# A three-layer graph attention kernel: masks kept as 1e30 or 0, row scores added on VectorE, the next W2 requested ahead of the z1 loads, and another order for the first two units

## The chip, the cores and the metric

The kernel runs on one core of one Trainium2 chip. The metric is the device time of one execution in microseconds. The kernel before takes 1298.38 us, the median of three runs (1298.05 to 1299.53). Engines are called by the names of the profile: PE is the matrix engine (TensorE; PEld its weight loads), DVE is VectorE, ACT is ScalarE, POOL is GpSimd, and SP is the sync engine, which here only issues DMAs. A name with a q (SPq, ACTq) is the instruction queue of that engine, where DMAs are issued.

## The reference, cut to what matters

Inputs are x [64, 128, 256] and adj [64, 128, 128]; there are three layers (L = 3). Each graph has 128 nodes, so a graph is one tile of 128 partitions.

```python
mask = adjacency_matrix.astype(jnp.float32) + jnp.eye(n, dtype=jnp.float32) > 0
x = node_features
for l in range(attn_w.shape[0]):
    si = x @ attn_w[l, :d]
    sj = x @ attn_w[l, d:]
    scores = si[:, :, None] + sj[:, None, :] + attn_b[l]
    scores = jnp.where(scores >= 0, scores, 0.2 * scores)
    scores = jnp.where(mask, scores, -jnp.inf)
    attn = jax.nn.softmax(scores, axis=-1)
    agg = jnp.einsum('bij,bjd->bid', attn, x)
    h = layernorm(x + agg, g1[l], beta1[l])
    ff = jax.nn.gelu(h @ W1[l] + b1[l], approximate=False) @ W2[l] + b2[l]
    x = layernorm(h + ff, g2[l], beta2[l])
```

The result is layernorm(x_input + x) over the features. Everything is float32; the kernel keeps that precision by splitting each operand of a product into a high and a low part and doing three products for one.

## The kernel before

**Units and steps.** Four graphs make a unit (G = 4), sixteen units a layer, so there are 48 units u = 0 to 47; u // 16 is the layer. The text calls the layers 0, 1 and 2. All engines run the same list of steps (run_steps, L272). In step t PE does the two products of the MLP of unit t (first_product eight times, c = 0 to 7, then second_product four times), the neighbour mix of unit t + 2 between c = 1 and c = 2 (mix_neighbours, L1212, the matmuls of L1187) and the transposes of the attention probabilities of unit t + 3 (transpose_probs, L1201) between the third and the fourth second_product. The other engines do what comes before and after these products, each in the order in which its step function lists it. There is no scheduler: each engine's order is written out by hand, and engines wait for each other on semaphores.

**DVE in a step** (L1085): add_mlp of the previous unit, then the low parts of the eight gelu tiles (act_low, L1001) with additions and statistics between them; then the scores of unit t + 3: masked_scores (L906) adds sj_rows, the column scores spread over all partitions, to offset; leaky_minimum takes the smaller of a score and 0.2 of it (L914) and the minimum over a row (L917). Scores are kept negated, so a blocked pair has a large positive value. Then a transpose of z1 in blocks (z_blocks, L979), the comparison of the adjacency (compare, L888), the dot products of unit t + 4 with the attention weights (token_dots, L863: four with wi_rows for the row scores si, four with wj_rows for the column scores sj), x_low (L929), h_low (L993, the low part of the normalised input of the next unit's MLP, needed by PE in L1260) and pt_low (L935). In layer 2 h_low stands ahead of x_low.

**POOL in a step** (L639): scale_residual (L607), the scales of the two normalisations (scales, L552 to L557, after the statistics of DVE), shift_residual (L614), in sixteen steps a piece of the next layer's weights (split_piece, L543 and L545), then offsets (L518), four instructions that make offset = 1e30 * blocked + neg_si for unit t + 4, and then scale_x and shift_x (L308, L313) of the previous unit, which wait for its normalised values from ACT (z2_done).

**ACT in a step** (L797): eight times gelu and high part (L755, L758), x_high, normalise1 (L707 into z, after POOL's scales), the softmax numerators (L693, after neg_max), h_high (L741, L747, after the DMA of z1), normalise2 (L707 into X), pt_high, and the table load for the next gelu (L762).

**SP in a step** (L446): it loads the mask of unit t + 4 from DRAM (load_mask, L342), or before step 12, while the masks are still being made, its adjacency; then turn_z (L387): store the block-transposed z1 and load it back with the features on the partitions; then spread_sj (L399): store the column scores and load them back, broadcast to all partitions; last the stores of weight pieces and masks. In the last step of a layer load_w1_halves and, behind all else, load_w2 bring the next layer's weights: load_w2 waits until the last product with the old W2 has ended. In the step after that PE waits for the new W2 ahead of the first second_product (L1271).

**The start.** The columns g1, beta1 and b1 come by seven DMAs of four-byte elements on ACT's queue, which also issues W1, five loads of parameter rows and W2 before ACT's first x_high. Units 0 and 1 go through the scores with PE's help (spread_scores); POOL splits W1 and W2 (L523, L525) between its other work. Step 0 has an order of its own (head).

## Time and profile before

| | before |
|---|---|
| median of three runs | 1298.38 us |
| profiled execution, its own time | 1298.82 us |
| its span | 1297.0 us |
| PE busy | 1201.4 us (93%) |
| PE weight loads busy | 1071.0 us (83%) |
| DVE busy | 1100.5 us (85%) |
| ACT busy | 1064.1 us (82%) |
| POOL busy | 907.0 us (70%) |
| mean granted PE clock | 0.979 of 2.4 GHz |

The span is the time from the first to the last instruction in the profile. A busy PE is one with matmuls in its pipeline; the profile gives each matmul its full latency, so two of them overlap. What PE loses is seen in the places where it stood idle, and in the time from one step to the next.

### The profile page before, as it was taken

The page shows a single profiled execution, that of the slowest core. Times are in us where ns is not written, and L with a number is a line of the kernel's source. Part 1 is how long each engine was busy: PE and PEld are TensorE (multiplying, and loading weights), DVE is VectorE, ACT ScalarE, POOL GpSimd, SP SyncE. Part 2 cuts the span into 40 slices and gives each one's busy share as a digit, 9 for nine tenths or more (in the row PEclk, how much of TensorE's full clock was granted, in tenths as well). Part 3 has the DMA queues.
Part 4 walks back from the last instruction along what each step waited for, and adds up shares of the span by engine and source line. Part 5 has one row for each costly group of instructions (what it writes and reads, how often), then busy time and mean ns, then how long its engine had stood idle before and what let it go on. Part 6 is the DMA issues. An engine that isn't in the chain of part 4 may idle for free.

```text
span 1297.0 us, 27566 instructions
## 1 busy us (share of the span) xinstructions
PE 1201.4 (93%) x7696; PEld 1071.0 (83%) x7696; DVE 1100.5 (85%) x2842; ACT 1064.1 (82%) x1915; POOL 907.0 (70%) x773
## 2 busy tenths in 40 slices
PE   1589999999999989999999999998999999999994
PEld 1478888888898879889888888987898888888884
DVE  4778998899898896898988988887898989989655
ACT  1578898898989896988988898897988888888862
POOL 3457676766646655767676466566599999999886
PEclk9689999999999999999999999998999999999997
DMA  8435333223222362231223122144223332333222
GB/s 240 130 131 164 122 122 113 75 89 97 76 74 66 95 209 72 83 98 66 82 88 92 66 66 66 51 146 135 78 82 105 112 109 91 101 106 101 86 76 67
DMA packets 124655, 130.66 MB, mean 101 GB/s; under 512 B 18608, under 2 KB 102832, under 8 KB 124592
## 3 DMA queue, kind: packets, MB, share of 16 engines
q1 hardware_dynamic: 117840, 125.83, 30.5%
q10 hardware_dynamic: 6752, 4.08, 1.2%
q8 instruction: 28, 0.46, 0.2%
q14 instruction: 35, 0.29, 0.1%
HBM read 83.51 MB, written 46.37 MB: 100 GB/s over the span
## 4 chain that ended last, share of the span: by engine, by line
PE 40%; DVE 21%; issue 14%; ACT 12%; POOL 5%; DMA 4%; ACTq 2%; DVEq 2%; SPq 1%; POOLq 0%
PE ps_hid L1256 18%; PE ps_hid L1260 11%; DVE neg_scores L906 6%; DVE dot_junk L863 4%; PE ps_mix L1187 3%; DVE neg_scores L914 3%; DVE ht_lo L993 3%; PE ps_mlp L1277 3%; PE ps_mlp L1278 2%; PE ps_mlp L1282 2%; ACT ps_hid L755 2%; ACT act_hi L758 2%; DMA w_lo<-w_parts 2%; ACT X L707 2%; ACT prob L693 2%
## 5 line engine op out<-in xcount | busy, mean ns | idle before, releaser
L1277 PE MATMUL ps_mlp<-w_hi,act_hi 128*128 128x256 f32 x1536 | 377.1, 284 | 10.1 <-DMA w_lo<-w_parts 10.1
L1278 PE MATMUL ps_mlp<-w_lo,act_hi 128*128 128x256 f32 x1536 | 372.9, 281 | 0.0
L1001 DVE TENSOR_TENSOR act_lo<-ps_hid,act_hi 128x512 fp32r<-128x512 f32 x384 | 261.8, 682 | 104.3 <-ACT act_hi L758 102.0
L755 ACT ACTIVATE ps_hid<-ps_hid,b_cols 128x512 f32<-128x512 f32 x384 | 253.3, 660 | 61.0 <-PE ps_hid L1260 40.8
L1277 PEld LDWEIGHTS ps_mlp<-w_hi,act_hi 128*128 128x128 f32 x1536 | 291.4, 190 | 13.1 <-DMA w_lo<-w_parts 11.0
L518 POOL TENSOR_SCALAR offset<-blocked,neg_si 128x128 f32<-128x128 f32 x192 | 141.3, 736 | 217.8 <-DVE neg_si L874 181.3
L1278 PEld LDWEIGHTS ps_mlp<-w_lo,act_hi 128*128 128x128 f32 x1536 | 291.7, 190 | 2.0
L1260 PE MATMUL ps_hid<-ht_lo,w_hi 128*128 128x512 f32 x768 | 244.9, 400 | 12.1 <-DVE ht_lo L993 12.0
L1256 PE MATMUL ps_hid<-ht_hi,w_hi 128*128 128x512 f32 x768 | 247.5, 403 | 9.3 <-DVE act_lo L1001 7.2
L1256 PE MATMUL ps_hid<-ht_hi,w_lo 128*128 128x512 f32 x768 | 242.5, 397 | 0.0
L758 ACT ACTIVATE act_hi<-ps_hid 128x512 fp32r<-128x512 f32 x384 | 229.8, 598 | 12.2
L1282 PE MATMUL ps_mlp<-w_hi,act_lo 128*128 128x256 f32 x1536 | 211.8, 280 | 0.0
L1282 PEld LDWEIGHTS ps_mlp<-w_hi,act_lo 128*128 128x128 f32 x1536 | 194.5, 189 | 0.0
L1260 PEld LDWEIGHTS ps_hid<-ht_lo,w_hi 128*128 128x128 f32 x768 | 142.8, 189 | 56.5 <-DVE ht_lo L993 23.8
L1256 PEld LDWEIGHTS ps_hid<-ht_hi,w_lo 128*128 128x128 f32 x768 | 145.1, 189 | 35.2
L1256 PEld LDWEIGHTS ps_hid<-ht_hi,w_hi 128*128 128x128 f32 x768 | 134.1, 189 | 47.2 <-DVE act_lo L1001 22.7
L959 DVE BATCH_NORM_STATS2 stats<-res 128x6 f32<-128x256 f32 x384 | 142.1, 413 | 0.0
L707 ACT ACTIVATE z<-res,scratch 128x256 f32<-128x256 f32 x192 | 99.9, 592 | 38.3 <-POOL scratch L557 37.0
L614 POOL TENSOR_TENSOR X<-X,c_rows 128x1024 f32 (+1 forms) x48 | 117.5, 2449 | 0.2
L313 POOL TENSOR_TENSOR X<-X,beta_rows 128x1024 f32 (+1 forms) x46 | 110.8, 2408 | 7.4 <-POOL X L308 6.5
L607 POOL TENSOR_TENSOR X<-z,g_rows 128x1024 f32 (+1 forms) x48 | 115.5, 2407 | 0.2
L308 POOL TENSOR_TENSOR X<-X,g_rows 128x1024 f32 (+1 forms) x46 | 110.8, 2408 | 6.5 <-ACT X L707 3.0
(78 smaller groups left out, 2001.0 us busy)
## 6 DMA issues: line engine op xcount, KB each, us to landing
z_parts<-res SPq DMA_DIRECT2D x47, 512.0 KB, 2.6
zt_raw<-z_parts SPq DMA_DIRECT2D x188, 128.0 KB, 2.9
sj_rows<-sj_parts SPq DMA_DIRECT2D x46, 256.0 KB, 5.2
blocked<-masks SPq DMA_DIRECT2D x32, 256.0 KB, 4.8
w_raw<-in_x_dram SPq DMA_DIRECT2D x15, 512.0 KB, 3.5
out_dram<-w_raw SPq DMA_DIRECT2D x15, 512.0 KB, 3.1
X<-in_x_dram SPq DMA_DIRECT2D x5, 1024.0 KB, 7.6
masks<-blocked SPq DMA_DIRECT2D x16, 256.0 KB, 5.1
```

Of the source, the lines that this page charges most:

```text
L518: pool.tensor_scalar(offset[:, b * N:(b + 1) * N], blocked[:, b * N:(b + 1) * N], MASKED, neg_si[:, b:b + 1], ALU.mult, ALU.add).then_inc( ...
L614: pool.tensor_tensor(by_graph(xg(u)), by_graph(xg(u)), rows4(c1_rows, u), ALU.add).then_inc(q_step, 1)
L707: act.activation(dst(b), src(b), ACT.Identity, bias=scratch[:, 3, first + b:first + b + 1], scale=scratch[:, 1, first + b:first + b + 1]). ...
L755: act.activation(ps_hid[c % 3][:, :], ps_hid[c % 3][:, :], ACT.Gelu, bias=col(b1_cols, u, c)).then_inc(gelu_done, 1)
L758: act.activation(act_hi[:, c, :], ps_hid[c % 3][:, :], ACT.Copy).then_inc(act_hi_done, 1)
L959: dve.bn_stats(stats[:, b, :], src(b)).then_inc(stats_done, 1)
L1001: dve.tensor_tensor(act_lo[:, c, :], ps_hid[c % 3][:, :], act_hi[:, c, :].bitcast(F32), ALU.subtract).then_inc(act_lo_done, 1)
L1256: pe.matmul(dst, w[:, k, cols], moving(ht_hi, k), start=(n + k == 0), stop=False)
L1260: last = pe.matmul(dst, w1_hi[:, k, cols], moving(ht_lo, k), start=False, stop=(k == KD - 1))
L1277: pe.matmul(dst, act_hi[:, c, tok], w2_hi[:, c, :], start=(c == 0), stop=False)
L1278: pe.matmul(dst, act_hi[:, c, tok], w2_lo[:, c, :], start=False, stop=False)
L1282: last = pe.matmul(dst, act_lo[:, c, tok], w2_hi[:, c, :], start=False, stop=(c == KF - 1))
```

## The change

The mask tile blocked now holds 1e30 or 0 instead of 1 or 0: compare is one scalar_tensor_tensor with a tile far (1e30, 0 on the diagonal). offset and the instructions that made it on POOL are gone; masked_scores is now four scalar_tensor_tensor on DVE, one for each graph, which add the column scores, the row score of the partition and the mask. The mask is loaded from DRAM straight into what masked_scores reads, later in SP's step. shift_residual stands ahead of scales, except in layer 2. load_w2 stands ahead of the z1 loads, and load_raw behind the mask's load. The columns come as rows by three DMAs and are transposed by PE. The DMAs of the start are spread differently over SP and ACT, and start and step 0 have a new order on all engines; x_low of units 1 to 3 moves to POOL there.

```diff
-            def turn_z(u):
+            def store_z(u):
                 if not (isinstance(u, int) and u == 1):
                     hold(sp, zt_in, 16 * C * (u - 1))
                 sp.wait_ge(z1_blocks_done, u)
                 sp.dma_start(z_parts, res1[:, :]).then_inc(z1_stored, 16)
+            def load_zt(u):
                 hold(sp, z1_stored, 16 * u)
                 hold(sp, ht_lo_done, u)
                 quarters = z_parts.rearrange("(a s) (c n) -> c s a n", a=C, c=C)
...
             def start():
...
                 load_x(0, 1, x_in[0])
...
                 load_adj(0)
                 load_x(1, 1, x_in[1])
+                load_adj(1)
+                first = 0
+                for src in (b1, g1, beta1):
...
                 load_x(2, 2, x_in[2])
+                for tile, src in ((g1_rows, g1), (c1_rows, beta1), (b2_rows, b2)):
+                    sp.dma_start(tile[:, :, :], rows_of(src)).then_inc(rows_in, 16)
                 store_mask(0)
-                sp.wait_ge(rows_in, 16 * N_ROWS)
-                sp.wait_ge(w2_in, 16)
-                store_mask(1)
                 sp.wait_ge(adj_landed, 16)
                 load_adj(2)
-                attn_rows(1, L, x_in[3])
+                spread_sj(2)
+                store_mask(1)
+                sp.wait_ge(adj_second_in, 16)
+                load_adj(3)
+                for tile, src in ((g2_rows, g2), (beta2_rows, beta2)):
+                    sp.dma_start(tile[:, :, :], rows_of(src)).then_inc(rows_in, 16)
+                store_mask(2)
+            def first_step():
...
                 load_x(4, 4, x_in[3])
-                spread_sj(2)
                 sp.wait_ge(adj_landed, 32)
-                load_adj(3)
-                store_mask(2)
+                load_adj(4)
+                spread_sj(3)
+                store_z(1)
+                load_zt(1)
                 store_mask(3)
-                spread_sj(3)
+                store_z(2)
+                spread_sj(4)
+                load_zt(2)
+                load_raw(1)
+                store_mask(4)
                 sp.wait_ge(adj_landed, 48)
...
+                if dots and not known:
                     load_adj(t + 4)
-                if raw is not None and not head:
-                    load_raw(raw)
...
                 if mix:
-                    turn_z(t + 2)
+                    store_z(t + 2)
...
+                if last_of is not None:
+                    load_w2(last_of + 1)
+                if mix:
+                    load_zt(t + 2)
                 if dots:
                     spread_sj(t + 4)
+                if dots and known:
+                    load_mask(t + 4)
                 if piece is not None:
                     store_piece(*piece)
+                if raw is not None:
+                    load_raw(raw)
...
-            def offsets(u, known=False):
...
-                for b in range(G):
-                    pool.tensor_scalar(offset[:, b * N:(b + 1) * N], blocked[:, b * N:(b + 1) * N], MASKED,
-                                       neg_si[:, b:b + 1], ALU.mult, ALU.add).then_inc(offset_done, 1)
+            def x_low(u):
+                pool.wait_ge(x_hi_done, u + 1)
+                pool.wait_ge(mix_mm, 2 * u)
+                pool.tensor_tensor(x_lo[:, :], xg(u), x_hi[:, :].bitcast(F32), ALU.subtract).then_inc(x_lo_done, 1)
...
-                offsets(0)
                 split_w1()
-                offsets(1)
                 scales(0, close=False)
-                offsets(2)
+                x_low(1)
                 pool.wait_ge(rows_in, 16 * N_ROWS)
                 pool.tensor_tensor(c1_rows[:, :, :], c1_rows[:, :, :], b2_rows[:, :, :], ALU.add).then_inc(c1_done, 1)
                 scale_residual(0)
                 split_w2()
+            def first_step():
+                scales(1, close=False)
+                x_low(2)
+                shift_residual(0)
+                scale_residual(1)
+                scales(2, close=False)
+                x_low(3)
+                shift_residual(1)
             def step(t, dots=True, scores=True, mix=True, mlp=True, close=True, out=False,
-                if head:
-                    scales(1, close=False)
-                    shift_residual(0)
-                    offsets(3)
...
+                if ahead and not add:
+                    shift_residual(t + 1)
                 if mix or close:
                     scales(t + 2, mix, close)
-                if ahead:
+                if ahead and add:
                     shift_residual(t + 1)
                 if out:
                     normalise3(t - 2)
                 if piece is not None:
                     split_piece(*piece)
-                if dots:
-                    offsets(t + 4, known)
                 if before_last:
...
             def start():
...
+                for tile, src in ((wj_rows, attn_w[0:1, D:2 * D]), (wi_rows, attn_w[0:1, 0:D])):
+                    act.dma_start(tile[:, 0:1, :], src.rearrange("(o l) d -> o l d", o=1).broadcast_to([P, 1, D])
+                                  ).then_inc(attn_in, 16)
+                act.dma_start(bias_attn[:, :], attn_b.rearrange("(o l) -> o l", o=1).broadcast_to([P, L])
+                              ).then_inc(attn_in, 16)
                 act.dma_start(w1_raw[:, :, :], W1[0, :, :].rearrange("(k p) f -> p k f", p=P)).then_inc(w1_in, 16)
-                for l in range(L):
-                    column(b1_cols[:, l, :], b1[l, :].rearrange("(k p) -> p k", p=P))
                 act.wait_ge(ident_done, 4)
...
-                dve.tensor_tensor(by_graph(blocked[:, :]), by_graph(adj_second[:, :] if second else adj_in[:, :]),
-                                  neg_ident[:, :].unsqueeze(1).broadcast_to([P, G, N]), ALU.is_le
-                                  ).then_inc(blocked_done, 1)
-            def masked_scores(u):
+                dve.scalar_tensor_tensor(by_graph(blocked[:, :]), by_graph(adj_second[:, :] if second else adj_in[:, :]),
+                                         0.0, far[:, :].unsqueeze(1).broadcast_to([P, G, N]), ALU.is_le, ALU.mult
+                                         ).then_inc(blocked_done, 1)
...
+            def masked_scores(u, kept=False):
                 first = isinstance(u, int) and u < 2
                 if first:
                     dve.wait_ge(scores_mm, u + 1)
                 else:
                     dve.wait_ge(sj_in, 16 * (u - 1))
-                dve.wait_ge(offset_done, G * u + G)
+                if kept:
+                    dve.wait_ge(mask_in, 16 * (u - NG + 1))
+                else:
+                    dve.wait_ge(blocked_done, u + 1)
+                hold(dve, neg_si_done, u + 1)
                 need(dve, prob_done, G * u)
-                if first:
-                    dve.tensor_tensor(neg_scores[:, :], ps_scores[:, :], offset[:, :], ALU.add
-                                      ).then_inc(neg_scores_done, 1)
-                else:
-                    dve.tensor_tensor(neg_scores[:, :].rearrange("p (b a r) -> p b a r", b=G, a=C),
-                                      sj_rows[:, :].rearrange("p (a b r) -> p b a r", b=G, a=C),
-                                      offset[:, :].rearrange("p (b a r) -> p b a r", b=G, a=C), ALU.add
-                                      ).then_inc(neg_scores_done, 1)
+                for b in range(G):
+                    tok = slice(b * N, (b + 1) * N)
+                    if first:
+                        last = dve.scalar_tensor_tensor(neg_scores[:, tok], ps_scores[:, tok], neg_si[:, b:b + 1],
+                                                        blocked[:, tok], ALU.add, ALU.add)
+                    else:
+                        last = dve.scalar_tensor_tensor(neg_scores[:, tok].rearrange("p (a r) -> p a r", a=C),
+                                                        sj_rows[:, :].rearrange("p (a b r) -> p b a r", b=G, a=C)[:, b],
+                                                        neg_si[:, b:b + 1],
+                                                        blocked[:, tok].rearrange("p (a r) -> p a r", a=C),
+                                                        ALU.add, ALU.add)
+                last.then_inc(neg_scores_done, 1)
...
-                token_dots(0)
+                source_dots(0, 0)
+                own_dots(0, G)
+                own_scores(0, G)
+                source_dots(1, 0)
                 compare(0)
                 masked_scores(0)
                 leaky_minimum(0)
                 x_low(0)
+                own_dots(1, G)
+                own_scores(1, G)
                 invert_sums(0)
                 pt_low(0)
-                token_dots(1)
-                compare(1)
+                source_dots(2, 0)
                 add_mix(0, 0)
                 add_mix(0, 1)
                 statistics1(0)
                 aggregate1(0)
+                compare(1)
                 masked_scores(1)
                 leaky_minimum(1)
-                token_dots(2)
+                own_dots(2, G)
+                own_scores(2, G)
                 compare(2)
-                x_low(1)
-                first_h_low()
-                invert_sums(1)
-                pt_low(1)
                 masked_scores(2)
                 leaky_minimum(2)
+                source_dots(3, 0)
+                invert_sums(1)
+                first_h_low()
+                pt_low(1)
+            def first_step():
+                act_low(0, 0)
+                add_mix(1, 0)
+                add_mix(1, 1)
+                act_low(0, 1)
+                statistics1(1)
+                aggregate1(1)
...
```

Where SP's queue stands in the last step of layer 0. Before, from the store of z1 to the loads of the raw weights of layer 2:

```order
L391 DMA z_parts<-res 128x1024
L396 DMA zt_raw<-z_parts 32x4x256 x4
L402 DMA sj_parts<-sj_blocks 128x32
L405 DMA sj_rows<-sj_parts 128x4x128
L383 DMA w_hi<-w_parts 128x4x512
L383 DMA w_lo<-w_parts 128x4x512
L346 DMA blocked<-masks 128x512
L356 DMA w_raw<-in_L_gnn_W_dram 128x2x1024
L357 DMA w_raw<-in_L_gnn_W_dram 128x8x256
```

And the same place now:

```order
L399 DMA z_parts<-res 128x1024
L391 DMA w_hi<-w_parts 128x4x512
L391 DMA w_lo<-w_parts 128x4x512
L407 DMA zt_raw<-z_parts 32x4x256 x4
L413 DMA sj_parts<-sj_blocks 128x32
L417 DMA sj_rows<-sj_parts 128x4x128
L354 DMA blocked<-masks 128x512
```

The two W2 loads have moved from behind the column scores' round trip to the first place behind the store of z1; the raw weights follow one unit later.

POOL in a step with a weight piece (the loop of steps 2 to 4), before. ISA and REGISTER_ALU rows are waits and register work:

```order
L607 TENSOR_TENSOR X<-z,g_rows 128x1024
L562 ISA
L565 ISA
L263 REGISTER_ALU
L552 TENSOR_SCALAR scratch<-moments 128x8
L553 TENSOR_SCALAR scratch<-moments 128x8
L554 REGISTER_ALU
L555 TENSOR_TENSOR scratch<-scratch,minus_half 128x8
L556 REGISTER_ALU
L557 TENSOR_TENSOR scratch<-scratch 128x8
L263 ISA
L614 TENSOR_TENSOR X<-X,c_rows 128x1024
```

Now, the same stretch:

```order
L620 TENSOR_TENSOR X<-z,g_rows 128x1024
L266 ISA
L627 TENSOR_TENSOR X<-X,c_rows 128x1024
L575 ISA
L578 ISA
L266 REGISTER_ALU
L565 TENSOR_SCALAR scratch<-moments 128x8
L566 TENSOR_SCALAR scratch<-moments 128x8
L567 REGISTER_ALU
L568 TENSOR_TENSOR scratch<-scratch,minus_half 128x8
L569 REGISTER_ALU
L570 TENSOR_TENSOR scratch<-scratch 128x8
```

The addition of c_rows has gone from behind the scales to ahead of them.

DVE from its first dot product to the first row minimum, before:

```order
L863 SCALAR_TENSOR_TENSOR dot_junk,si_raw<-X,wi_rows 128x256 x4
L863 SCALAR_TENSOR_TENSOR dot_junk,neg_sj<-X,wj_rows 128x256 x4
L874 TENSOR_SCALAR neg_si<-si_raw,bias_attn 128x4
L888 TENSOR_TENSOR blocked<-adj_in,neg_ident 128x512
L903 TENSOR_TENSOR neg_scores<-ps_scores,offset 128x512
L914 SCALAR_TENSOR_TENSOR neg_scores<-neg_scores 128x512
L917 TENSOR_REDUCE neg_max<-neg_scores 128x4
```

And now:

```order
L866 SCALAR_TENSOR_TENSOR dot_junk,first_neg_sj<-X,wj_rows 128x256 x4
L866 SCALAR_TENSOR_TENSOR dot_junk,si_raw<-X,wi_rows 128x256 x4
L896 TENSOR_SCALAR neg_si<-si_raw,bias_attn 128x4
L866 SCALAR_TENSOR_TENSOR dot_junk,first_neg_sj<-X,wj_rows 128x256 x4
L912 SCALAR_TENSOR_TENSOR blocked<-adj_in,far 128x512
L933 SCALAR_TENSOR_TENSOR neg_scores<-ps_scores,neg_si,blocked 128x128 x4
L946 SCALAR_TENSOR_TENSOR neg_scores<-neg_scores 128x512
L949 TENSOR_REDUCE neg_max<-neg_scores 128x4
```

The column scores of unit 0 come first and those of unit 1 are done before the comparison; the single addition of 512 elements has become four of 128.

## Rows read from the trace of the kernel before

**Rows 1.** Timeline of PE, first mix matmul of some steps: start us, us, engine, line.
```profile
90.72 0.28 PE L1187 MATMUL ps_mix<-x_hi,pt_hi 128*128 128x256 f32 x1
...
293.24 0.29 PE L1187 MATMUL ps_mix<-x_hi,pt_hi 128*128 128x256 f32 x1
...
466.79 0.28 PE L1187 MATMUL ps_mix<-x_hi,pt_hi 128*128 128x256 f32 x1
...
499.23 0.28 PE L1187 MATMUL ps_mix<-x_hi,pt_hi 128*128 128x256 f32 x1
...
523.62 0.28 PE L1187 MATMUL ps_mix<-x_hi,pt_hi 128*128 128x256 f32 x1
...
725.12 0.29 PE L1187 MATMUL ps_mix<-x_hi,pt_hi 128*128 128x256 f32 x1
...
874.17 0.28 PE L1187 MATMUL ps_mix<-x_hi,pt_hi 128*128 128x256 f32 x1
...
905.54 0.28 PE L1187 MATMUL ps_mix<-x_hi,pt_hi 128*128 128x256 f32 x1
...
1211.77 0.28 PE L1187 MATMUL ps_mix<-x_hi,pt_hi 128*128 128x256 f32 x1
```
**Rows 2.** Timeline of one step with a weight piece, layer 0, all engines.
```profile
203.13 2.40 POOL L614 TENSOR_TENSOR X<-X,c_rows 128x1024 f32 x1
203.85 2.24 DVE L906 TENSOR_TENSOR neg_scores<-sj_rows,offset 128x512 f32<-128x512 f32 x1
...
212.00 2.07 ACT L707 ACTIVATE X<-res,scratch 128x256 f32 x4
...
212.88 3.49 POOL L518 TENSOR_SCALAR offset<-blocked,neg_si 128x128 f32<-128x128 f32 x4 [4.63 <-DVE neg_si L874]
...
213.89 1.30 DVE L993 TENSOR_TENSOR ht_lo<-zt_raw,ht_hi 128x1024 fp32r<-128x1024 f32 x1
...
215.25 0.73 PE L1260 MATMUL ps_hid<-ht_lo,w_hi 128*128 128x512 f32 x2 [0.68 <-DVE ht_lo L993]
```
**Rows 3.** The masked addition over the whole span: ns min/median/max, first and last start.
```profile
L906 DVE TENSOR_TENSOR neg_scores<-sj_rows,offset x46: 655/2238/3339, 49.2 to 1199.1; 128x512 f32<-128x512 f32 x46
```
**Rows 4.** Groups of instructions: line, engine, operation, shapes, count, busy us, mean ns.
```profile
L863 DVE SCALAR_TENSOR_TENSOR dot_junk<-X,wj_rows 128x256 f32<-128x256 f32 x192 | 71.8, 428 | 0.0
...
L545 POOL TENSOR_TENSOR w_raw<-w_raw,piece_hi 128x512 f32 (+1 forms) x16 | 24.3, 1521 | 2.9 <-POOL piece_hi L543 2.7
```
**Rows 5.** Timeline of two neighbouring steps of layer 2.
```profile
1019.35 2.79 DVE L914 SCALAR_TENSOR_TENSOR neg_scores<-neg_scores 128x512 f32<-128x512 f32 x1
...
1045.79 2.08 ACT L707 ACTIVATE z<-res,scratch 128x256 f32<-128x256 f32 x4 [2.66 <-POOL scratch L557]
```
**Rows 6.** Timeline of SP and PE at the first layer switch.
```profile
463.99 0.40 PE L1256 MATMUL ps_hid<-ht_hi,w_hi 128*128 128x512 f32 x1
...
464.78 1.76 SPq L396 DMA_DIRECT2D zt_raw<-z_parts  x4
...
470.52 0.51 SPq L383 DMA_DIRECT2D w_hi<-w_parts  x1
...
482.42 0.58 PE L1277 MATMUL ps_mlp<-w_hi,act_hi 128*128 128x256 f32 x1 [5.45 <-DMA w_lo<-w_parts]
```
**Rows 7.** Busy time by window: stretch, its length, engines' busy us, granted clock, DMA share, GB/s.
```profile
480.00:485.00 5.00, 2.58 (x12) 2.58 (x13) 4.93 (x13) 4.09 (x12) 0.42 (x1) 0.54 1.04 391
```
**Rows 8.** Timeline of the start, all engines.
```profile
20.84 1.06 ACT L684 ACTIVATE x_hi<-X 128x1024 fp32r<-128x1024 f32 x1 [4.94 <-issue]
...
42.72 1.19 PE L1256 MATMUL ps_hid<-ht_hi,w_hi 128*128 128x512 f32 x2 [1.86 <-ACT ht_hi L733]
...
47.44 4.52 POOL L525 TENSOR_TENSOR w_lo<-w_raw,w_hi 128x2048 fp32r<-128x2048 f32 x1
...
49.17 3.34 DVE L906 TENSOR_TENSOR neg_scores<-sj_rows,offset 128x512 f32<-128x512 f32 x1 [4.68 <-DMA sj_rows<-sj_parts]
...
72.24 0.58 PE L1187 MATMUL ps_mix<-x_hi,pt_hi 128*128 128x256 f32 x1 [4.05 <-DVE pt_lo L935]
```

313 lines of the change are left out of this document (162 added, 151 removed).

## The prediction

> **What bounds the kernel now.** I read the shares of busy time first, then PE's waits, then the times at which PE begins one fixed piece of work in each step, and last a single step with all engines side by side. The busy shares say that PE is the fullest engine but not what the distance to a full PE consists of. The step starts do. The shortest step of the trace runs from 499.23 to 523.62, 24.39 us [rows 1], and I take that as what PE needs when nothing holds it up. From 90.72 to 1211.77 there are 44 steps; at 24.39 each they would take 1073.2 us and they take 1121.0. The 47.9 us of excess lie as follows [rows 1]: 7.4 in the 8 steps up to 293.24 and 2.8 in the 7 up to 466.79 (layer 0); 8.0 in the switch to layer 1 (466.79 to 499.23); 6.4 in the 8 steps from 523.62 to 725.12 and 2.7 in the 6 up to 874.17 (layer 1); 7.0 in the second switch (to 905.54); 13.6 in the 12 steps of layer 2 up to 1211.77. What lies ahead of 90.72 is the start.
>
> In layers 0 and 1 PE waits in each step for the low part of the next unit's input. One step shows the reason [rows 2]. DVE reaches the masked addition at 203.85 and needs 2.24 us for it, while the median is 2.24 and the shortest 0.66 [rows 3]. POOL's two-input addition (L614) started at 203.13 and ended at 205.53; DVE's ended 0.56 later. So a DVE instruction with two SBUF inputs that comes up during such a POOL instruction stands until that one is done, and 1.6 us of every such step are this. From there on DVE works without a pause to the low part at 213.89 to 215.19, and PE, which wanted it about 0.8 earlier, waits at 215.25.
>
> **The scores: one addition of 512 becomes four of 128.** No row shows a 128-element scalar_tensor_tensor from SBUF. From below, a quarter of the 0.655 [rows 3] each, together 0.66; from above, a 256-element one with its accumulator takes 0.43 [rows 4], together 1.7. I take 0.25 each, 1.0 in all, as the elements halve and something fixed stays. The 1e30 mask costs DVE nothing: the comparison stays one two-input instruction. The Trainium skill, page "VectorE: DVE Perf Modes", section on the TRN2 errata, speaks against splitting: a large tile pays the fixed SBUF latency once, many small tiles pay it each. With its 58 cycles plus one per element at 0.96 GHz the four would take 0.78 us and the one 0.59, an estimate that charges the split 0.2 us; with it in place of my 0.35 the saving of a step would be 0.15 us larger. Rows 3 show how little that is: from 0.66 to 2.24 us the same form differs by its place alone.
>
> That place changes. shift_residual now comes ahead of scales, so L614 is over long before the scores: POOL's offsets go (four, 3.49 us with DVE beside them, begun at 212.88 [rows 2]), scale_x no longer waits for them but for ACT's normalised values, ready at 214.07 [rows 2], and all POOL work up to the scales moves some 2 us earlier; the added 2.4 us ahead of the scales fit, as the scales wait for DVE's statistics anyway.
>
> In steps without a weight piece POOL is then idle at the scores: DVE saves 2.24 less 1.0, 1.2 us, which is more than the 0.4 to 0.5 us of excess such a step has. So the 2.8 + 2.7 go, 5.5 us.
>
> In the 16 steps with a piece, split_piece moves into L614's old place, and its subtraction L545 takes 1.52 us [rows 4], behind a cast. In layer 0 it begins in the midst of the four additions, in layer 1 behind them but in front of the leaky minimum. Either way I estimate that DVE stands about 1 us again, most of L545's 1.52. I give layer 0 0.2 of its 0.9 a step back (1.6), layer 1 0.5 of its 0.8 (4.0). Layers 0 and 1 together: 11 us; between 3 (DVE at the upper price and locked each time) and 19.3 (all of it).
>
> **Layer 2.** shift_residual stays behind the scales here, so the lock stays: the leaky minimum at 1019.35 took 2.79 behind L614 [rows 5]. What goes is POOL's 3 us of offsets, and with them ACT's wait for the scales, 2.66 us at 1045.79 [rows 5]. The next limit is the row minimum, which stays behind L614: I estimate that it comes 0.5 to 1.4 us earlier (what four additions spare at 0.43 each, and what they spare at 0.25 each with some of ACT's wait). The mean step of layer 2 is 25.5 (24.39 and 13.6 / 12) and becomes about 24.9. 12 steps at 0.65 give 8 us (4 to 13.6).
>
> **W2 ahead of z1.** W2 is requested at 470.52, behind the z1 loads of 464.78 and the round trip of the column scores, and PE stands 5.45 us until 482.42 [rows 6]. The request needs only the end of the old layer's last product, and PE began the next unit right behind that, at 463.99 [rows 6]; two first products of 1.4 us follow up to the mix at 466.79 [rows 1]. That is 6 us earlier; the same transfer time gives a landing at 476.3 against PE's need at 476.97, and the broadcast of column scores no longer runs in front of it. The switch costs 8.0 of which only 5.45 is the wait: PE's clock was granted at 0.54 after it, the level of 1.2 GHz [rows 7], and that goes with the wait. What is late next: z1 and the column scores queue behind 2 MB of weights. z1 is read only for the next unit's input, most of a step later; the column scores land about when DVE wants them, and DVE has the slack that PE's floor leaves. 14.5 of the 15.0; at least 10.
>
> **The start.** Three things hold it. ACT begins at 20.84 although unit 0 is long there, 4.94 us of it being DMA issue [rows 8]; these DMAs are now fewer and mostly on SP. The scores of unit 2 wait 4.68 us for their column scores and then 3.34 instead of 0.66 behind POOL's W2 split, which began at 47.44 [rows 8]; now sj of unit 2 goes out before the first mix is added. And the mix of unit 2 is 4.05 us late, at 72.24. First: the first product of step 0 moves from 42.72 to about 37.5. ACT could gain more, but the W1 split (as long as the 4.52 of W2's) now falls on unit 0's leaky minimum. Second: from 42.72 to 72.24 are 29.5 us for 8 first products at 1.4, a mix at 1.4 and transposes, 13 at full clock; of the 16.5 over that I take 10 back. Together 15 us; 5 if only the first part comes, 21 with all of it. The Trainium skill, page "DMA: Bandwidth & Descriptors", section "Issuing engines are not separate DMA queues", says that spreading DMAs over issuing engines saves only sequencer time, usually small. By it the first part would be near nothing and the start would give 10; the row has 4.94 us of just that time on ACT's path, and I go by the row.
>
> **The sum.** 15 + 14.5 + 11 + 8 = 48.5 off the profiled execution's own 1298.8 us gives 1250.3. The median of three is 0.4 below that execution, so 1250.
>
> **The rivals.**
> A, the start gives 5 or less: the new order puts several waits on data (the raw columns by three DMAs and a transpose, rows on SP behind x) in front of the same engines, and DVE's list is now so full that PE finds its next input no earlier. For it: DVE's first two units hold all the old work. Against: the waits named above are for things now asked for earlier. 1260 to 1262.
> B, the lock moves to the low part in layer 0's piece steps. scale_x, with two inputs and the size of L614's 2.40 [rows 2], used to wait for offsets until DVE was past h_low; now it starts when ACT's normalised values are ready. Both chains hang on the row minimum: h_low began at 213.89, ACT's values were ready at 214.07 [rows 2], so h_low keeps its lead by 0.2 us or a little more. If scale_x comes first, h_low ends some 1.4 later than before. 8 steps at 1.6 over my forecast: 1263.
> C, the slower one: the same in all 29 steps of layers 0 and 1. It decides where ACT reaches z2 before DVE reaches h_low; in steps without a piece ACT has its table load to do before the softmax, which speaks against. 29 steps at 1.4 are 41 us lost; with the start, the switches and layer 2 (37.5) gained and the 11 not: 1302. The Trainium skill, page "Advanced Engine Details and Errata", section "VectorE Performance Modes", says that the second Vector SBUF port is shared with GpSimd and that the two block each other. The trace agrees: L906 stood 1.6 us behind L614 [rows 2].
> D, DVE is the bound whatever I do: four additions at 0.43, each with its lock, give nothing in layers 0 and 1 and half in layer 2: 1265.
>
> **How the numbers follow.** Forecast 0.62, with its own range 1236 to 1262; A 0.13; B 0.09; C 0.05; D 0.11. What a measurement of this kernel can tell from no change is 0.2%, 2.6 us. All cases but C are faster; with something for mistakes of the working: faster 0.92, same 0.02, slower 0.06. The range: all best ends together are 69 us, 1229, all worst 22, 1276, and neither set comes together often; 1232 to 1270 leaves out C, and the tails of the others.
>
> **What would show it.** Step starts of 24.4 in steps without a piece, 25.1 in layer 0's with one; masked additions of 0.2 to 0.3 us, no L614 beside them; no wait for w_lo and no clock of 0.54 after the switches; layer 2 at 24.9 with no ACT wait for scales over 0.5; first product of step 0 near 37.5 and the mix of unit 3 near 76 instead of 90.72. The low part of the input standing over 1.3 us behind a scale_x would show B or C. It is wrong if PE waits for z1 or for column scores behind W2, or if the steps of layer 0 stay at 25.3.

## The result: 1279.65 us, 1.4% faster and not the 3.7% forecast, and the profile after

| | before | after |
|---|---|---|
| median of the first comparison | 1298.4 us | 1279.65 us |
| runs | 1298.05 to 1299.53 | 1278.30 to 1284.37 |
| ratio to before, 95% interval | | 0.9861 (0.9833 to 0.9888) |
| the same in a second comparison | 1296.84 us | 1281.53 us, ratio 0.9881 (0.9856 to 0.9905) |
| profiled execution, its own time | 1298.82 us | 1278.30 us |
| its span | 1297.0 us | 1276.2 us |
| DVE busy | 1100.5 us | 1108.2 us |
| POOL busy | 907.0 us | 753.9 us |

The forecast was 1250 with a range of 1232 to 1270. The direction was right, the size was not, and the range did not hold the time.

PE's step starts in the changed kernel (timeline of PE, first mix matmul of some steps; start us, us) answer [rows 1]:

```profile
100.26 0.58 PE L1237 MATMUL ps_mix<-x_hi,pt_hi 128*128 128x256 f32 x1 [1.93 <-DVE pt_lo L967]
128.14 0.27 PE L1237 MATMUL ps_mix<-x_hi,pt_hi 128*128 128x256 f32 x1
302.19 0.27 PE L1237 MATMUL ps_mix<-x_hi,pt_hi 128*128 128x256 f32 x1
472.24 0.28 PE L1237 MATMUL ps_mix<-x_hi,pt_hi 128*128 128x256 f32 x1
497.53 0.28 PE L1237 MATMUL ps_mix<-x_hi,pt_hi 128*128 128x256 f32 x1
718.87 0.28 PE L1237 MATMUL ps_mix<-x_hi,pt_hi 128*128 128x256 f32 x1
864.60 0.28 PE L1237 MATMUL ps_mix<-x_hi,pt_hi 128*128 128x256 f32 x1
890.47 0.27 PE L1237 MATMUL ps_mix<-x_hi,pt_hi 128*128 128x256 f32 x1
1191.62 0.28 PE L1237 MATMUL ps_mix<-x_hi,pt_hi 128*128 128x256 f32 x1
```

Set beside those of before, stretch by stretch (us; the mix of unit 4 began at 115.80 before):

| stretch | before | after | change | forecast |
|---|---|---|---|---|
| start, to the mix of unit 4 | 115.80 | 128.14 | +12.3 | -15 |
| rest of layer 0 | 350.99 | 344.10 | -6.9 | -11 for layers 0 and 1 |
| first switch | 32.44 | 25.29 | -7.2 | -14.5 for both |
| layer 1 | 374.94 | 367.07 | -7.9 | |
| second switch | 31.37 | 25.87 | -5.5 | |
| layer 2, to the last row | 306.23 | 301.15 | -5.1 | -8 |
| what is left of the span | 85.2 | 84.6 | -0.6 | |

The last six lines give 33.2 of the 33.5 that the forecast put on them. That the two sums meet is partly luck: layers 0 and 1 gave 3.8 more than forecast, the switches 1.8 and layer 2 2.9 less. The first line is the miss, 27 us wide. There DVE stood beside POOL, which means that one of its instructions took far longer than its usual time and ended only when POOL's had ended (timeline of the start, DVE, POOL, ACT and PE, and the busy time of one window with the granted clock as the third number from the end):

```profile
10.56 0.42 DVE L866 SCALAR_TENSOR_TENSOR dot_junk<-X,wj_rows 128x256 f32<-128x256 f32 x1 [9.54 <-DMA bias_attn<-in_L_gnn_attn_b_dram]
...
16.19 4.54 POOL L538 TENSOR_TENSOR w_lo<-w_raw,w_hi 128x2048 fp32r<-128x2048 f32 x1
16.31 4.70 DVE L866 SCALAR_TENSOR_TENSOR dot_junk<-X,wj_rows 128x256 f32<-128x256 f32 x1
24.34 0.40 ACT L709 ACTIVATE prob<-neg_scores,neg_max 128x128 f32<-128x128 f32 x1 [16.21 <-DVE neg_max L949]
...
41.81 6.50 DVE L936 SCALAR_TENSOR_TENSOR neg_scores<-sj_rows,neg_si,blocked 128x128 f32<-128x128 f32 x4
43.85 2.42 POOL L620 TENSOR_TENSOR X<-z,g_rows 128x1024 f32<-128x1024 f32 x1
48.26 4.49 POOL L538 TENSOR_TENSOR w_lo<-w_raw,w_hi 128x2048 fp32r<-128x2048 f32 x1
48.34 4.95 DVE L946 SCALAR_TENSOR_TENSOR neg_scores<-neg_scores 128x512 f32<-128x512 f32 x1
55.62 1.19 DVE L1016 TENSOR_TENSOR ht_lo<-ps_mix,ht_hi 128x1024 fp32r<-128x1024 f32 x1
56.86 1.22 PE L1310 MATMUL ps_hid<-ht_lo,w_hi 128*128 128x512 f32 x2 [10.79 <-DVE ht_lo L1016]
...
90.91 2.52 POOL L620 TENSOR_TENSOR X<-z,g_rows 128x1024 f32<-128x1024 f32 x1
91.16 3.35 DVE L1025 TENSOR_TENSOR ht_lo<-zt_raw,ht_hi 128x1024 fp32r<-128x1024 f32 x1
94.56 1.22 PE L1310 MATMUL ps_hid<-ht_lo,w_hi 128*128 128x512 f32 x2 [5.29 <-DVE ht_lo L1025]
94.50:100.00 5.50, 3.78 (x8) 2.48 (x8) 5.46 (x14) 2.52 (x4) 2.23 (x1) 0.50 0.00 0
```

ACT is early now, as the change intended: where DMA issue kept it until 20.84 [rows 8], it now waits for DVE's row minimum from 8.1 to 24.34. DVE has that one late because it begins at 10.56 (8.57 before), when the attention bias has landed, and because two dot products of unit 1, now ahead of the scores of unit 0, stand 2.10 and 4.70 us beside the W1 split. At 41.81 the scores of unit 2, now ahead of the first low part of the input, stand behind scale_residual(0) and the W2 split: 11.45 us where free ones take 1.13 + 0.69. PE stands 10.79 us for the low part that follows them.

Those 10.79 us are not what makes the start longer than before, because the kernel before lost as much in the same stretch, in waits of 6.61 us for the probabilities of unit 2 and 4.05 for its mix [rows 8]; from the first mix to that of unit 2 it took 46.2 us, the changed kernel 46.4 (timeline of PE in the kernel before):

```profile
55.70 1.12 PE L1209 MATMUL ps_scores<-ident,prob 128*128 128x128 f32 x4 [6.61 <-ACT prob L693]
```

At the first mixes of units 0, 2, 3 and 4 the changed kernel is 2.5, 2.7, 9.5 and 12.3 us behind the one before (28.56 against 26.02, 74.93 against 72.24, then the rows above). So 6.8 of the 12.3 are lost between the mixes of units 2 and 3. There POOL's x_low of unit 3, shift_residual(0) and scale_residual(1), from 85.84 to 93.43, meet two dot products of DVE (2.64 and 2.56 us) and the low part (3.35), and PE waits 5.29 and 1.93 us. Its clock is then granted at 0.50, the level of 1.2 GHz, until 106, which falls into the stretch that loses the next 2.8. The 10.79 us are why the gain that was forecast for step 0 did not come.

In the steps the additions look as forecast (timeline of DVE, POOL, PE and ACT in layers 0 and 2):

```profile
214.68 2.17 DVE L936 SCALAR_TENSOR_TENSOR neg_scores<-sj_rows,neg_si,blocked 128x128 f32<-128x128 f32 x4
214.78 1.40 POOL L558 TENSOR_TENSOR w_raw<-w_raw,piece_hi 128x512 f32 x1 [0.20 <-POOL piece_hi L556]
...
362.73 1.13 DVE L936 SCALAR_TENSOR_TENSOR neg_scores<-sj_rows,neg_si,blocked 128x128 f32<-128x128 f32 x4
...
1052.69 2.40 POOL L627 TENSOR_TENSOR X<-X,c_rows 128x1024 f32 x1
1053.44 2.60 DVE L936 SCALAR_TENSOR_TENSOR neg_scores<-sj_rows,neg_si,blocked 128x128 f32<-128x128 f32 x4
1052.88 2.09 ACT L723 ACTIVATE z<-res,scratch 128x256 f32<-128x256 f32 x4 [0.38 <-POOL scratch L570]
1057.51 0.40 ACT L709 ACTIVATE prob<-neg_scores,neg_max 128x128 f32<-128x128 f32 x1 [1.24 <-DVE neg_max L949]
```

The four additions take 1.13 us alone, 2.17 where the split of a weight piece meets them and 2.60 behind shift_residual in layer 2. Before it was 2.24 nearly everywhere [rows 2, 3]. At the switch W2 is requested ahead of the rest, PE has no wait for it, and what is late next is the mask (timeline of SP and DVE):

```profile
469.63 0.37 SPq L391 DMA_DIRECT2D w_hi<-w_parts  x1
...
480.67 0.38 SPq L417 DMA_DIRECT2D sj_rows<-sj_parts  x1
481.14 0.46 SPq L354 DMA_DIRECT2D blocked<-masks  x1
...
486.36 1.14 DVE L936 SCALAR_TENSOR_TENSOR neg_scores<-sj_rows,neg_si,blocked 128x128 f32<-128x128 f32 x4 [2.08 <-DMA blocked<-masks]
```

### The profile page after: what moved, and what is told of

The parts are those of the page before. It is cut to its first block, busy times and chain, and to the rows that moved or that the text cites. A ratio compares the mean times of both kernels' runs of the same rounds, so it can differ in the third digit from the quotient of the medians.

```text
span 1276.2 us, 27240 instructions
## 1 busy us (share of the span) xinstructions
PE 1193.7 (94%) x7697; PEld 1068.6 (84%) x7697; DVE 1108.2 (87%) x2983; ACT 1065.5 (83%) x1916; POOL 753.9 (59%) x584
## 4 chain that ended last, share of the span: by engine, by line
PE 63%; DVE 15%; issue 7%; ACT 7%; DMA 2%; DVEq 1%; POOL 1%; SPq 1%; ACTq 0%; POOLq 0%
PE ps_hid L1306 23%; PE ps_hid L1310 12%; PE ps_mlp L1327 8%; PE ps_mlp L1332 8%; PE ps_mlp L1328 8%; DVE neg_scores L936 4%; PE ps_mix L1237 4%; DVE dot_junk L866 2%; DVE neg_scores L946 2%; ACT X L723 1%; ACT ps_hid L771 1%; ACT act_hi L774 1%; DMA sj_parts<-sj_blocks 1%; DVE ht_lo L1025 1%; ACT zt_raw L757 1%
## 5 line engine op out<-in xcount | busy, mean ns | idle before, releaser
L1327 PE MATMUL ps_mlp<-w_hi,act_hi 128*128 128x256 f32 x1536 | 372.7, 282 | 0.0
L1328 PE MATMUL ps_mlp<-w_lo,act_hi 128*128 128x256 f32 x1536 | 368.4, 279 | 0.0
L1033 DVE TENSOR_TENSOR act_lo<-ps_hid,act_hi 128x512 fp32r<-128x512 f32 x384 | 262.3, 683 | 110.4 <-ACT act_hi L774 108.7
L312 POOL TENSOR_TENSOR X<-X,g_rows 128x1024 f32 (+1 forms) x46 | 120.5, 2619 | 345.7 <-ACT X L723 345.7
L771 ACT ACTIVATE ps_hid<-ps_hid,cols 128x512 f32<-128x512 f32 x384 | 253.5, 660 | 70.0 <-PE ps_hid L1310 48.6
L991 DVE BATCH_NORM_STATS2 stats<-res 128x6 f32<-128x256 f32 x384 | 142.2, 413 | 0.0
L709 ACT ACTIVATE prob<-neg_scores,neg_max 128x128 f32<-128x128 f32 x192 | 74.9, 391 | 62.4 <-DVE neg_max L949 50.8
L627 POOL TENSOR_TENSOR X<-X,c_rows 128x1024 f32 (+1 forms) x48 | 116.2, 2420 | 5.7 <-POOL X L620 5.0
L620 POOL TENSOR_TENSOR X<-z,g_rows 128x1024 f32 (+1 forms) x48 | 116.0, 2417 | 0.0
```

Source lines behind the costliest of these rows:

```text
L312: eng.tensor_tensor(by_graph(xg(u)), by_graph(xg(u)), rows4(g2_rows, u), ALU.mult).then_inc(x_step, 1)
L620: pool.tensor_tensor(by_graph(xg(u)), by_graph(z1[:, :]), rows4(g1_rows, u), ALU.mult).then_inc(q_step, 1)
L627: pool.tensor_tensor(by_graph(xg(u)), by_graph(xg(u)), rows4(c1_rows, u), ALU.add).then_inc(q_step, 1)
L771: act.activation(ps_hid[c % 3][:, :], ps_hid[c % 3][:, :], ACT.Gelu, bias=col(b1_cols, u, c)).then_inc(gelu_done, 1)
L991: dve.bn_stats(stats[:, b, :], src(b)).then_inc(stats_done, 1)
L1033: dve.tensor_tensor(act_lo[:, c, :], ps_hid[c % 3][:, :], act_hi[:, c, :].bitcast(F32), ALU.subtract).then_inc(act_lo_done, 1)
```

## The experiments

All kernels but the last two are made from the changed one, before_shift and old_start from the kernel before. Each ratio is to the kernel before on the same chip; its median was 1298.4 us in the first comparison and 1296.8 to 1297.0 in the later ones, and the changed kernel's own runs lie between 1277.16 and 1288.43. So a difference of two or three us from its 1279.65 says little by itself, and the readings below rest on the rows. Line numbers shift by a few with each edit.

**hold_w2: POOL's W2 split held back.**

```diff
                 x_low(1)
+                pool.wait_ge(neg_max_done, 3)
                 pool.wait_ge(rows_in, 16 * N_ROWS)
```

> The changed kernel, with one wait more on POOL in the start: the addition of the c rows, scale_residual of unit 0 and the W2 split begin only when DVE has the row minimum of unit 2. Theory L (a DVE instruction with two SBUF inputs stands behind POOL's): the masked additions of unit 2 take 1.1 us instead of 6.50 and their leaky minimum 0.7 instead of 4.95, the first low part of the input begins near 47 us instead of 55.62, PE's wait of 10.79 us for it falls to 2 or 3, and the kernel takes 1272 us, 7 to 8 less than the 1279.65 of the changed kernel. Theory O (DVE's list ahead of that low part is simply too long): the four additions shrink but the wait stays above 8 us, and the time is within 2 us of 1279.65. Should POOL be too late with W2, PE waits for W2's low part ahead of the first second product, which stands near 75 us; by L the split ends near 55.

1275.45 us, ratio 0.9839 (0.9820 to 0.9858). Its start (DVE, POOL and PE):

```profile
42.03 1.14 DVE L937 SCALAR_TENSOR_TENSOR neg_scores<-sj_rows,neg_si,blocked 128x128 f32<-128x128 f32 x4
43.20 0.69 DVE L947 SCALAR_TENSOR_TENSOR neg_scores<-neg_scores 128x512 f32<-128x512 f32 x1
...
46.59 2.52 POOL L620 TENSOR_TENSOR X<-z,g_rows 128x1024 f32<-128x1024 f32 x1
46.84 2.55 DVE L867 SCALAR_TENSOR_TENSOR dot_junk<-X,wj_rows 128x256 f32<-128x256 f32 x1
...
52.90 1.22 PE L1311 MATMUL ps_hid<-ht_lo,w_hi 128*128 128x512 f32 x2 [7.48 <-DVE ht_lo L1017]
```

The additions and the minimum are free (1.14, 0.69), which shows the cause of the 11.45 us. But the held block falls on the four dot products that come next; three of them stand 2.0 to 2.6 us, and PE's wait falls to 7.48 and not to 2 or 3. The mix of unit 4 begins at 123.04, 5.1 us earlier than in the changed kernel. Theory L holds for the instruction and had the sum wrong: a POOL block held back takes the next two-input instructions instead.

**h_first: DVE's order alone.**

```diff
                 compare(2)
+                invert_sums(1)
+                first_h_low()
+                pt_low(1)
                 masked_scores(2)
                 leaky_minimum(2)
                 source_dots(3, 0)
-                invert_sums(1)
-                first_h_low()
-                pt_low(1)
```

> The changed kernel, with DVE's order alone changed in the start: the first low part of the input (L1016) and the low part of the probabilities of unit 1 stand ahead of the scores of unit 2. Theory L (the lock): PE's wait of 10.79 us for the low part shrinks to about 1, since an operation that reads PSUM doesn't stand behind POOL; but the scores of unit 2 still stand 9.6 us beside the W2 split, and PE waits some 6 to 8 us for their probabilities after its third first product. Gain 2 to 5 us: 1276. Theory O (the order alone is the cause): the whole 9 us come back, 1270.

1276.98 us, ratio 0.9847 (0.9831 to 0.9864), as L said (timeline of DVE, POOL and PE):

```profile
44.24 1.23 DVE L1016 TENSOR_TENSOR ht_lo<-ps_mix,ht_hi 128x1024 fp32r<-128x1024 f32 x1 [2.12 <-ACT ht_hi L749]
44.61 2.39 POOL L620 TENSOR_TENSOR X<-z,g_rows 128x1024 f32<-128x1024 f32 x1
45.98 7.98 DVE L936 SCALAR_TENSOR_TENSOR neg_scores<-sj_rows,neg_si,blocked 128x128 f32<-128x128 f32 x4
...
57.14 1.12 PE L1259 MATMUL ps_scores<-ident,prob 128*128 128x128 f32 x4 [6.67 <-ACT prob L709]
```

The low part, with one input in PSUM, ran its usual 1.23 us beside POOL; the additions, both inputs in SBUF, stood again, 7.98 us. Order alone moves PE's wait to the next thing it needs; the mix of unit 4 comes 1.5 us earlier (126.62).

**w2_old: W2 requested last again.**

```diff
-                if last_of is not None:
-                    load_w2(last_of + 1)
                 if mix:
                     load_zt(t + 2)
                 if dots:
                     spread_sj(t + 4)
+                if last_of is not None:
+                    load_w2(last_of + 1)
```

> The changed kernel with load_w2 back behind the z1 loads and the column scores, as before. If the early request is what shortened the switches: step times at the two switches go from 25.3 and 25.9 back to 32.4 and 31.4, with PE waits of about 5.5 us for the low part of W2 and a granted clock near 0.54 behind them; 12.6 us more than the changed kernel, 1292. If the new order of SP's queue (masks behind the column scores) had already removed the wait: under 4 us more.

1285.73 us, ratio 0.9925 (0.9896 to 0.9954). The switches take 30.7 and 29.8, 9.4 us more than in the changed kernel; the two steps behind each give 1.4 of it back, so that the net is 8.0 and not 12.6. The mechanism is there (PE, then busy time by window with the granted clock as the third number from the end):

```profile
484.52 0.58 PE L1327 MATMUL ps_mlp<-w_hi,act_hi 128*128 128x256 f32 x1 [3.81 <-DMA w_lo<-w_parts]
484.00:490.00 6.00, 5.48 (x26) 5.48 (x27) 4.74 (x14) 3.48 (x10) 0.00 (x0) 0.52 0.05 21
```

3.81 us of waiting instead of 5.45 [rows 6], and the clock at the level of 1.2 GHz behind it. Of the 12.7 us that the two switches themselves gained, 3.3 do not come from the early W2.

**shift_old: shift_residual behind the scales again.**

```diff
-                if ahead and not add:
-                    shift_residual(t + 1)
                 if mix or close:
                     scales(t + 2, mix, close)
-                if ahead and add:
+                if ahead:
                     shift_residual(t + 1)
```

> The changed kernel with shift_residual behind the scales in all steps, as before; the four additions and the missing offsets stay. If the place of shift_residual is what the steps of layers 0 and 1 gained: the four additions take about 2.6 us in each of the 29 steps instead of 1.13 or 2.17, steps with a piece take 25.3 instead of 24.86 (layer 0), those without one 24.6 to 24.9 instead of 24.29; together some 8 to 12 us more, 1289. If the missing offsets and the shorter form were the gain: less than 3 us more.

1314.68 us, ratio 1.0142 (1.0122 to 1.0161): 35 us slower than the changed kernel and 18 slower than the one before. The sign was right and the size far off. One step with a piece (POOL and DVE):

```profile
215.94 2.42 POOL L627 TENSOR_TENSOR X<-X,c_rows 128x1024 f32 x1
216.69 3.99 DVE L934 SCALAR_TENSOR_TENSOR neg_scores<-sj_rows,neg_si,blocked 128x128 f32<-128x128 f32 x4
219.17 1.36 POOL L558 TENSOR_TENSOR w_raw<-w_raw,piece_hi 128x512 f32 x1 [0.20 <-POOL piece_hi L556]
```

One instruction stands once, at its start: 2.24 [rows 3]. Four in a row can stand at each of their borders: the first behind L627, a later one behind the split of the weight piece, 3.99 together. Steps with a piece take 26.7, those without 25.3. So with shift_residual in its old place the rest of the change makes the kernel slower than before. That the split into four is the reason is argued from these rows: they take 1.75 us longer than the one instruction did, and the steps with a piece are 1.3 us longer than before. No run has the split alone.

**start_new: another start.** Its expectation describes it; the core of the diff:

```diff
+                pool.wait_ge(x_lo_done, 1)
                 split_w1()
                 scales(0, close=False)
+                pool.wait_ge(neg_max_done, 3)
                 x_low(1)
...
                 scales(2, close=False)
+                pool.wait_ge(ht_lo_done, 2)
                 x_low(3)
```

> The changed kernel with another start. POOL holds the W1 split until DVE has the low part of x of unit 0, and holds its low part of x of unit 1, the c rows, scale_residual(0) and the W2 split until DVE has the row minimum of unit 2, and its low part of x of unit 3 until DVE has the second low part of the input. DVE does the scores of unit 0 and its mix ahead of the dot products of units 1 and 2, and no dot product stands ahead of the first low part of the input. Theory L (the lock costs what the start lost): row minimum of unit 0 near 18 us instead of 24.2, first mix near 23 instead of 28.6, the first low part of the input near 42 instead of 55.6, the mix of unit 4 near 112 instead of 126 to 128; the kernel takes 1265 us. Rival (the lock only moves on to the next instructions of DVE, as behind the held W2 split): less than 6 us gained, 1275.

1272.86 us, ratio 0.9819 (0.9803 to 0.9836). In the trace the first mix begins at 21.20 (28.56), the first low part at 42.74 (55.62), the mix of unit 3 at 87.27 (100.26). Then the gain shrinks: PE waits 5.30 us for the mix of unit 3 and 5.25 for the low part of the input of unit 2, and the mix of unit 4 is at 121.25, not 112. The second wait begins with an adjacency that lands 1.98 us late, the case that after_again and raw_late take up. Of 14.7 us expected, 6.8 came.

**x_dve: the low parts of x of units 1 to 3 on DVE.**

```diff
-                x_low(1)
...
-                x_low(2)
...
-                x_low(3)
+                x_low(1)
                 pt_low(1)
...
+                x_low(2)
                 pt_low(2)
...
+                x_low(3)
                 pt_low(3)
```

(The removed lines are POOL's, the added ones DVE's.)

> The changed kernel with the low parts of x of units 1 to 3 back on DVE (3 times 1.2 us). If POOL's x_low was what DVE stood behind there (2.1 us at a dot product, 2.0 at neg_si, 2.2 at a dot product): 2 to 3 us gained, 1277. If those stands were hidden beside the waits that follow: DVE is only fuller, 1 to 3 us lost, 1281.

1277.13 us, ratio 0.9848 (0.9831 to 0.9864), as expected if DVE stood behind POOL's x_low. The difference of 2.5 us from the changed kernel's median lies within the spread of that kernel's own runs, though, so the run alone settles little.

**mask_first: the mask ahead of the column scores.**

```diff
                     load_zt(t + 2)
-                if dots:
-                    spread_sj(t + 4)
                 if dots and known:
                     load_mask(t + 4)
+                if dots:
+                    spread_sj(t + 4)
```

> The changed kernel with the mask's load ahead of the column scores' round trip in SP's list (steps 12 on). At the two switches DVE waited 4.7 us in all for the mask, whose load now stands behind W2, z1 and the column scores. If that wait is the rest of what the switches cost (25.3 and 25.9 with two steps of 24.7 behind each): 2 to 3 us less than the changed kernel, 1277. If the column scores are as late as the mask: no change, 1279.6.

1285.60 us, ratio 0.9905 (0.9887 to 0.9922). The switches show nothing gained: the four steps from the first switch on took 100.1 (99.4 in the changed kernel), those from the second 99.1 (99.9). The column scores are as late as the mask. The time is longer for a reason that has nothing to do with the edit, step 1, below.

**shift_l2: shift_residual ahead of the scales in layer 2 too.**

```diff
-                if ahead and not add:
+                if ahead:
                     shift_residual(t + 1)
                 if mix or close:
                     scales(t + 2, mix, close)
-                if ahead and add:
-                    shift_residual(t + 1)
```

> The changed kernel with shift_residual ahead of the scales in layer 2 as well. The four additions take 1.1 us instead of 2.6. But POOL has no slack there: its scales began 0.86 us after scale_residual had ended, so with 2.4 us more ahead they start 1.6 us later, ACT's normalise 1.6 later, and the softmax 0.4 later although its row minimum is 1.5 earlier. If ACT's path through the scales decides: steps of 25.6 instead of 25.25, 4 us more, 1284. If the row minimum decides: steps of 24.6, 8 us less, 1272.

1284.94 us, ratio 0.9898 (0.9869 to 0.9928); 6 us of that is again step 1. The last eight steps of layer 2 took 25.68 instead of 25.25, close to the 25.6 that ACT's path through the scales gave; the first four were shorter by 0.9 together, and layer 2 took 2.7 us more in all, not 4 (DVE and ACT in one step):

```profile
1059.69 1.11 DVE L934 SCALAR_TENSOR_TENSOR neg_scores<-sj_rows,neg_si,blocked 128x128 f32<-128x128 f32 x4
1060.80 2.08 ACT L721 ACTIVATE z<-res,scratch 128x256 f32<-128x256 f32 x4 [2.03 <-POOL scratch L570]
```

The additions are free, and ACT waits 2.03 us for the scales instead of the 0.38 at 1052.88 in the changed kernel.

**after_again and raw_late: step 1.** The first is the changed kernel itself, the second this:

```diff
                 load_zt(2)
-                load_raw(1)
                 store_mask(4)
...
                     load_adj(t + 4)
+                if isinstance(t, int) and t == 1:
+                    load_raw(1)
```

> The changed kernel once more, beside the three below. Its four runs so far lay between 1278.3 and 1284.4, wider than the 1.5 us of the kernel before, and two kernels with the same start lost 8 to 9 us more in step 1 than its profile shows, where the adjacency of unit 5 landed 2.2 to 2.9 us after DVE wanted it. If that is a race that every execution runs anew: runs again spread over 5 us or more. If the two kernels were different for a reason of their own: all runs within 2 us of 1279.

> The changed kernel with the load of the raw weights (2 MB) behind the adjacency of unit 5 instead of ahead of it. If DVE's compare of unit 5 waits for the adjacency behind these weights, and the dot products, neg_si and the low part behind it then stand beside POOL's scale_x and shift_x: no wait for the adjacency, the mix of unit 4 at 126 in every run, the runs within 2 us, median 1277. If POOL's first weight piece, 1 us later now, falls on the masked additions instead: the additions of step 1 take 2.2 or more and about 1 us of it comes back, 1278.

after_again: 1281.53 us, and its six runs lie between 1277.16 and 1288.43. raw_late: 1278.76, its four between 1278.16 and 1279.57. The profile of after_again is one of its long runs (DVE, POOL and PE):

```profile
121.96 0.69 DVE L912 SCALAR_TENSOR_TENSOR blocked<-adj_in,far 128x512 f32<-128x512 int32 x1 [2.27 <-DMA adj_in<-in_adj_dram]
124.90 2.40 POOL L312 TENSOR_TENSOR X<-X,g_rows 128x1024 f32<-128x1024 f32 x1 [5.14 <-ACT X L723]
124.99 2.60 DVE L866 SCALAR_TENSOR_TENSOR dot_junk<-X,wj_rows 128x256 f32<-128x256 f32 x1
127.76 2.05 DVE L896 TENSOR_SCALAR neg_si<-si_raw,bias_attn 128x4 f32<-128x4 f32 x1
129.74 3.39 POOL L620 TENSOR_TENSOR X<-z,g_rows 128x1024 f32 x1
130.95 3.27 DVE L1025 TENSOR_TENSOR ht_lo<-zt_raw,ht_hi 128x1024 fp32r<-128x1024 f32 x1
134.27 1.22 PE L1310 MATMUL ps_hid<-ht_lo,w_hi 128*128 128x512 f32 x2 [7.61 <-DVE ht_lo L1025]
```

The adjacency, queued behind 2 MB of raw weights, is 2.27 us late. It was issued at 113.54 and landed 8.4 us later; in the first profile of the same kernel it was issued at 111.16 and DVE reached it 8.9 us later, just late enough not to wait. The late one pushes DVE's last dot product behind the start of POOL's scale_x, and then it, neg_si and the low part stand one after the other. The mix of unit 4 was at 137.6 there and at 128.6 in raw_late, with the mix of unit 3 at 102.4 and 102.2: 2.3 us of lateness become 9. It was at 128.1 in the first profile of the kernel, and at 136.3 and 134.2 in mask_first and shift_l2, whose adjacency was 2.88 and 2.21 us late. This is close to rival B's mechanism, in one step and by chance; the low part stands behind scale_residual (L620) and not behind scale_x. With the adjacency first there is no wait for it and the four runs lie within 1.4 us, but neither branch of the expectation came as written: the mix of unit 4 is at 128.6 and not 126, and the additions of step 1 take 1.13. start_best, with the same edit, still spreads over 4 us in five runs.

**start_best: the new start without what it still lost.** start_new, with raw_late's edit, x_low on DVE, and POOL's shift_residual(0) and scale_residual(1) behind the row minimum of unit 3. DVE's first dot products of unit 4 (own_dots) also come later in step 1, behind the low part of the probabilities of unit 3, which the expectation does not name.

> The kernel with the new start (1272.9 before) with the raw weights behind the adjacency, the low parts of x on DVE, and POOL's shift_residual(0) and scale_residual(1) held until the row minimum of unit 3. Theory L adds up what the new start still lost beside POOL: 5.6 us at the low part of an activation, 5.3 at the probabilities of unit 3, 5.3 at the low part of the input of unit 2, and 2 us of step 1; less 3 times 1.2 us of DVE. Mix of unit 4 near 109 instead of 121, time 1261. If the waits only move on: over 1268.

1262.51 us, ratio 0.9739 (0.9726 to 0.9752), the fastest kernel of the study, 34 us below the one before. The mix of unit 4 is at 112.68, against 121.25 in start_new and 109 expected. PE still waits 3.31 us at its first low part and 3.4 in step 1. With all that the new start only equals the old one: the mix of unit 4 was at 112.73 and 112.77 in the two kernels below, which keep the old start.

**before_shift: the kernel before with one line moved.**

```diff
                     scale_residual(t + 1)
+                if ahead and not add and not head:
+                    shift_residual(t + 1)
                 if mix or close:
                     scales(t + 2, mix, close)
-                if ahead:
+                if ahead and (add or head):
                     shift_residual(t + 1)
```

> The kernel before with one edit: shift_residual ahead of the scales in layers 0 and 1; offsets stay on POOL, one addition of 512 elements stays on DVE, start and switches are the old ones. If the place of shift_residual is all that the steps gained: the masked addition takes 0.66 us in steps without a piece and these take 24.4; with one, the subtraction of the split meets it, 24.9 to 25.3; together 8 to 12 us less than before, 1287. If scale_x, still behind the offsets, now meets something of DVE's, or if the missing offsets were the gain: less than 4 us.

1276.20 us, ratio 0.9840 (0.9826 to 0.9854): faster than the expectation, and no slower than the whole change. The masked addition over the span (ns min/median/max):

```profile
L908 DVE TENSOR_TENSOR neg_scores<-sj_rows,offset x46: 656/681/2553, 47.6 to 1177.7; 128x512 f32<-128x512 f32 x46
```

Against 655/2238/3339 before [rows 3]. Layers 0 and 1 take 343.4 and 366.3 us, 16.2 less than before and 1.4 less than in the changed kernel, with the offsets still on POOL. I had put the price of the subtraction meeting a 512-element addition too high: steps with a piece took 24.4 in layer 1, where the changed kernel needs 24.56. Layer 2 stayed at 306.3. The switches are 2.2 us shorter than before, with W2 where it was. The mix of unit 4 came 3.1 earlier, but 2.4 of that is there at the first mix (23.63 against 26.02), ahead of anything that the edit touches. So the rows account for 18.4 to 19.1 us of the 20.6 between the medians.

**old_start: all gains of the steps, with the old start.** before_shift, with load_w2 right behind the store of z1 and the raw weights at the end of SP's step.

```diff
-            def turn_z(u):
+            def turn_z(u, last_of=None):
...
                 sp.dma_start(z_parts, res1[:, :]).then_inc(z1_stored, 16)
+                if last_of is not None:
+                    load_w2(last_of + 1)
...
-                if raw is not None and not head:
-                    load_raw(raw)
...
-                if last_of is not None:
-                    load_w2(last_of + 1)
+                if raw is not None and not head:
+                    load_raw(raw)
```

> The kernel before with shift_residual ahead of the scales in layers 0 and 1, W2 requested right behind the store of z1, and the raw weights at the end of SP's step; start, offsets and the one addition of 512 elements are the old ones. It took 1276.2 without the two moves on SP's queue; undoing the early W2 in the changed kernel cost 8.0 us of step time. If the parts add up, 1268, and then the rest of the change (the new start, the four additions, no offsets) makes the changed kernel 11 us slower than this one: 12 to 13 lost in the start, 1 in layers 0 and 1, 5 gained in layer 2. If the early W2 hurts where the offsets stay on POOL (mask and column scores late behind W2): over 1273.

1266.23 us, ratio 0.9759 (0.9746 to 0.9773), 2 us from the expectation. The parts add up, and the two moves on SP's queue need nothing else of the change: switches of 25.7 and 26.05 us. The changed kernel's median is 13.4 above this one. In the two profiles it is 9.4 (spans of 1276.2 and 1266.8): 15.4 lost up to the mix of unit 4 (128.14 against 112.77), 5.7 gained in layer 2. The other 4 us of the medians are not explained; they are of the size of the changed kernel's step 1.

## Why the prediction was wrong, point by point

**The start, +12.3 instead of -15: the step that failed.** It stands in the prediction as "of the 16.5 over that I take 10 back", and, for the first part, "ACT could gain more, but the W1 split [...] now falls on unit 0's leaky minimum". I read the stretch from its waits as they were [rows 8] and subtracted them, although I had just shown for the steps that a two-input instruction stands behind POOL's. I didn't lay POOL's list beside DVE's new one. That would have shown the dot product of unit 1 on the W1 split (4.70 us), and the scores of unit 2, now ahead of the first low part, on scale_residual and the W2 split (11.45 us instead of 1.8). hold_w2 and h_first show that POOL's block makes these instructions long; they give 5.1 and 1.5 of the 27 us back. The rest of the miss stands in what the sum did not look at: DVE's later beginning, and the stretch between the mixes of units 2 and 3, where another block of POOL meets DVE (2.64, 2.56 and 3.35 us) and the loss against the kernel before is largest. start_best, which moves most of these pairs apart, has 15 us back at the mix of unit 4 (112.68). That is where the old start has it too, and no run came near the 101 that the forecast implied; whether that can be had stays open. ACT's DMA issue went as forecast, but the first product of step 0, put at 37.5, began at 44.03, and the mix of unit 3, put near 76, at 100.26. Rival A said that the start gives 5 or less; it had no case for a loss, and so the range ended at 1270.

**The scores.** Four additions at 0.25 were priced at 1.0 and take 1.13. The split itself was treated as a small fixed charge. Alone it costs 0.47 (1.13 against 0.66). The estimate in the prediction from the Trainium skill, page "VectorE: DVE Perf Modes", section on the TRN2 errata, was 0.2; the measurement decides, though the direction is the page's. The larger price is exposure: in shift_old the four took 3.99 us where the one had taken 2.24 [rows 2].

**Steps of layers 0 and 1.** Forecast 11, measured 14.8. Without a piece they went to 24.29, all of the excess and 0.1 below my floor; with one to 24.86 (forecast 25.1) and 24.56 (24.7). I charged too much for L545. The floor itself was misread: 24.39 was not the shortest step, as the one from 442.66 to 466.79 took 24.1. The reason given, the place of shift_residual, is confirmed twice, by taking it out (shift_old) and by doing it alone (before_shift). The four additions without offsets add nothing to it on balance: the move alone gives 16.2, the whole change 14.8. In layer 0's steps with a piece the place helps behind the additions: these went only from 2.24 to 2.17, the leaky minimum from 0.98 (206.12) to 0.69 and the low part of the input from 1.30 to 1.19, together the 0.5 that the step gained.

**Layer 2.** Forecast 8, measured 5.1. The term mis-sized is the row minimum, "0.5 to 1.4 us earlier". DVE reaches the additions 0.75 us after L627 has begun, and the four need 2.60. ACT's wait for the scales fell to 0.38, as forecast, and its wait for the row minimum is 1.24.

**The switches.** Forecast 14.5, measured 12.7. No wait for W2 and no clock of 0.54, as forecast (1.00 from 480 to 490). The mask was late, not the column scores alone; I had not priced what stands behind 2 MB of weights. The early W2 is worth 9.4 of it, or 8.0 with the two steps behind each switch (w2_old). Of the other 3.3, 2.2 come with the moved addition (before_shift); the last 1.1 is open, as the raw weights' load left the switch with the same change.

**The rivals.** B and C, the lock on the low part, did not come in the steps: h_low kept its lead at 1.19 us. Something close to B's mechanism came once, in step 1, in some of the runs, where a late adjacency took the lead away. D is refuted by the 24.29.

## What to carry to other kernels

Before instructions are reordered on one of VectorE and GpSimd, write the other's list beside it with its durations, and look for pairs that meet, above all those that both read two tensors from SBUF; the pairs ahead of what PE needs next are the price, and holding one back can merely move it to the next pair, as in hold_w2. A single moved line that ends such a pair (shift_residual) can be worth more than a rewrite around it, so try each line of a large change alone. Splitting a long instruction in such a place gives it more borders at which to stand.

## What the runs showed of the hardware

The lock, as the text calls this standing of one engine behind the other, works both ways and goes by whole instructions. In the long step 1 of after_again DVE's dot product (0.42 us alone) took 2.60 and ended 0.29 us after POOL's L312; a moment later POOL's two-input multiplication stretched to 3.39 us beside DVE's x_low. I had not expected that instructions with one tensor input stand too: neg_si, a TENSOR_SCALAR of 4 columns that takes 0.19 us, took 2.05 there and 2.24 at 69.31 in the changed kernel, and a copy-like TENSOR_SCALAR of POOL (L536, 2.10 us) held DVE's dot product as well (14.28, 2.10). Statistics, transposes of 32 x 32 blocks, row minima and everything with an input in PSUM kept their times beside POOL's: in the changed kernel the longest that overlapped a POOL instruction took 0.43 (L991), 1.24 (L1011), 0.69 (L949) and 0.69 us (L1033), as without one. The Trainium skill, page "GPSIMD Engine Reference", section "Key points", says that GpSimd contends with DVE instructions in a 2-port mode or with two SBUF inputs. The trace agrees for two SBUF inputs, the kind of L906 in the prediction's example, and for the other kind if neg_si ran in such a mode, which no row names.

A DMA that landed 2.3 us late once, in step 1, cost up to 9 us. The runs of that kernel spread over 11 us in six executions and over 1.4 in four with the adjacency first; only two of the executions with the adjacency last were profiled, one long and one short, so that the whole spread comes from this step is likely and not shown. Where runs of one kernel differ that much, compare step starts before the medians.
